# The head variance's inverse root as one Pool power, in place of a VectorE reciprocal and a ScalarE square root

**Profiler page.** How to read it: one execution, slowest core, us unless ns; L and a number is a source line. 1 busy time by engine, 2 the same in 40 slices (tenths; PEclk the granted TensorE clock), 3 DMA queues, 4 the chain that set the end, 5 groups by cost and what they waited for, 6 DMA issues and landing times.

```text
span 618.9 us, 7090 instructions
## 1 busy us (share of the span) xinstructions
PE 487.2 (79%) x2168; PEld 301.9 (49%) x2168; DVE 411.7 (67%) x764; ACT 230.6 (37%) x405; POOL 244.4 (39%) x256
## 2 busy tenths in 40 slices
PE   1797457799679889899688889799687886578973
PEld 0232004436356566436356655455366664257972
DVE  3446995973389966883499948853799917426741
ACT  3033022345433446065423345172433432365531
POOL 1032552132256640248166630546366610254442
PEclk9979557799988998799899999799789987699986
DMA  9302000101000010002100011012000000000000
GB/s 325 129 1 51 1 5 30 38 1 51 0 1 1 1 57 1 34 19 68 34 2 1 1 56 34 0 41 78 0 0 0 0 17 34 1 34 1 1 2 34
DMA packets 9356, 18.30 MB, mean 30 GB/s; under 512 B 1328, under 2 KB 5744, under 8 KB 9328
## 3 DMA queue, kind: packets, MB, share of 16 engines
q1 hardware_dynamic: 8240, 14.56, 7.2%
q10 hardware_dynamic: 1088, 3.41, 1.5%
HBM read 12.72 MB, written 2.10 MB: 24 GB/s over the span
## 4 chain that ended last, share of the span: by engine, by line
PE 38%; issue 26%; DVE 15%; POOL 15%; ACT 3%; DMA 1%; POOLq 1%; SPq 0%; DVEq 0%; ACTq 0%
PE bank L926 15%; PE bank L936 11%; POOL xm L351 9%; POOL SA L345 4%; DVE SA L696 4%; PE bank L1128 3%; PE bank L1013 2%; PE bank L947 2%; DVE SA L691 2%; PE bank L919 1%; DMA rowt<-rows 1%; PE bank L1121 1%; DVE tj L676 1%; DVE xm L725 1%; ACT qd L585 1%
## 5 line engine op out<-in xcount | busy, mean ns | idle before, releaser
L345 POOL TENSOR_TENSOR SA<-SA,rT 128x512 f32<-128x512 f32 x64 | 81.3, 1271 | 111.8 <-DVE SA L696 111.8
L696 DVE TENSOR_TENSOR_SCAN SA<-wS,SA 128x512 f32<-128x512 f32 x64 | 90.5, 1413 | 2.5
L992 PE MATMUL bank<-kd,qd 128*128 128x256 f32 x256 | 75.3, 421 | 17.7 <-ACT qd L585 12.7
L1013 PE MATMUL bank<-Vd,xm 128*128 128x18 f32 x512 | 67.2, 265 | 27.2 <-DVE On L739 26.8
L464 ACT ACTIVATE xm<-xm 128x512 f32<-128x512 f32 x64 | 40.3, 630 | 124.3 <-POOL xm L351 124.3
L1013 PEld LDWEIGHTS bank<-Vd,xm 128*128 128x128 f32 x512 | 63.9, 195 | 45.6 <-issue 40.9
L351 POOL TENSOR_TENSOR xm<-xm,nmx 128x512 f32<-128x512 f32 x64 | 66.6, 1041 | 36.6 <-DVE nmx L730 35.2
L926 PE MATMUL bank<-xm,Wt 128*128 128x512 f32 (+1 forms) x144 | 67.6, 610 | 2.5 <-DVE tj L676 2.5
L329 POOL TENSOR_TENSOR xm<-tj,xs 128x512 f32<-128x512 f32 x24 | 27.7, 1176 | 104.6 <-DVE tj L676 82.7
L992 PEld LDWEIGHTS bank<-kd,qd 128*128 128x128 f32 x256 | 51.5, 209 | 30.6 <-ACT qd L585 18.1
L725 DVE TENSOR_TENSOR xm<-bank,mt 128x512 f32<-128x512 f32 x64 | 43.0, 673 | 25.8 <-PE bank L992 25.8
(11 more groups left out here) (126 smaller groups left out, 764.1 us busy)
## 6 DMA issues: line engine op xcount, KB each, us to landing
xt<-x SPq DMA_DIRECT2D x5, 512.0 KB, 3.4
ct<-ctxT SPq DMA_DIRECT2D x4, 512.0 KB, 3.2
hid<-x SPq DMA_DIRECT2D x4, 512.0 KB, 3.4
Wt<-wpack ACTq DMA_DIRECT2D x1, 1856.0 KB, 12.3
out<-x SPq DMA_DIRECT2D x3, 512.0 KB, 2.6
Wt<-wpack ACTq DMA_DIRECT2D x1, 1024.0 KB, 7.7
mt<-mask SPq DMA_DIRECT2D x8, 128.0 KB, 2.7
xn<-sx SPq DMA_DIRECT2D x8, 128.0 KB, 3.0
```

Source lines behind the costliest of these rows:

```text
L345: eng.tensor_tensor(at, at, rT[:, (t // Q) % 2, :, :], MUL).then_inc(q_pr, 1)
L696: eng.tensor_tensor_scan(at.rearrange(fl), wS[:, h, :, :].rearrange(fl), at.rearrange(fl), 0.0, MUL, ADD).then_inc(d_sc, 1)
L992: m = mm(bank[SCB[t % 2]][:, 256 * i:256 * i + 256], qd[:, h, bb, 2 * i:2 * i + 2, :].rearrange("p g l -> p (g l)"), kd[:, h, bb, :, :].re ...
L1013: m = mm(bank[OB][:, 18 * i:18 * i + 18], PTs[:, t % 2, 2 * i:2 * i + 2, :].rearrange("p k s -> p (k s)"), Vd[:, bb, 2 * h + i % 2, :, :]. ...
```

**Timings so far.**

| what | value |
|---|---|
| time, median of 3 runs | 621.74 us (620.78 to 624.87) |
| the profiled execution | 620.68 us, span 618.9 us |
| TensorE products, busy | 487.2 us (79%) |
| VectorE, busy | 411.7 us (67%) |
| Pool, busy | 244.4 us (39%) |
| ScalarE, busy | 230.6 us (37%) |
| mean granted TensorE clock | 0.887 of full speed |
| VectorE reciprocal vi, line 772 | 4 times, 0.95 us each |
| ScalarE root rg, line 516 | 4 times, 0.31 us each |
| a table load of ScalarE ahead of line 516, and one ahead of the tanh of line 520 | 1.28 us each |
| Pool product of 128 x 512, line 345 | 64 times, 1.27 us each |

**Computes.**

```
_, out = jax.lax.scan(step, s0, rkvw)            # the state and its reading
og = out.reshape(b, l, h, s_)                    # s_ = 8
m = og.mean(-1, keepdims=True)
va = ((og - m) ** 2).mean(-1, keepdims=True)
og = ((og - m) / jnp.sqrt(va + 1e-05)).reshape(b, l, e) * gn_w + gn_b
x1 = x + og * g @ Wo.T
xc = _ln(x1, ln2_w, ln2_b)
...
return x1 + rr * (kk @ Wfv.T)                    # then the cross attention
```

**Patch.** VectorE still writes vs, the variance plus the epsilon. Pool then raises vs to the power -0.5 straight into rg, with a broadcast column of the constant -0.5 as the exponent. This is the first thing that Pool does in part one. The tile vi and two semaphores go, and the spread waits for Pool. VectorE's add to vs now waits for the previous group's power.

```diff
-        vi = sb("vi", [P, P])
...
+            def head_rstd(g):
+
+                pool.wait_ge(d_vs, g + 1)
+                pool.wait_ge(p_sp, g)
+                eng.tensor_tensor(rg[:, :], vs[:, :], mhalf[:, 0:1].to_broadcast([P, P]), ALU.pow).then_inc(q_rg, 1)
+
...
             def part_one(a, c, f):
 
+                if c is not None:
+                    head_rstd(c)
                 if a is not None:
                     add_mixes(a, 0, 6)
                 if c is not None:
...
-                if c is not None:
-                    act.wait_ge(d_vi, c + 1)
-                    act.wait_ge(p_sp, c)
-                    eng.activation(rg[:, :], vi[:, :], ACT.Sqrt).then_inc(a_sd, 1)
...
                 if c is not None:
                     dve.wait_ge(p_var, c + 1)
+                    dve.wait_ge(q_rg, c)
                     eng.tensor_scalar(vs[:, :], bank[VAR][:, 0:P], 1e-5, None, ADD).then_inc(d_vs, 1)
-                    dve.wait_ge(d_vs, c + 1)
-                    dve.wait_ge(a_sd, c)
-                    eng.reciprocal(vi[:, :], vs[:, :]).then_inc(d_vi, 1)
...
                 if c is not None:
-                    pe.wait_ge(a_sd, c + 1)
+                    pe.wait_ge(q_rg, c + 1)
                     pe.wait_ge(d_V, c * 4 + 4)
```

More of the change, by code:

```diff
@@ L206, in xattn_kernel @@
             sem, "p_vr d_ss d_s0 a_s0 d_a d_sc q_pr p_rd a_oc a_sq d_ws d_wv".split())
-        (p_var, d_vs, d_vi, a_sd, p_sp, d_t1, d_t2, d_og, p_wo, d_x1, d_mixc, p_fk, a_rk, a_kk, p_fr, a_tr, p_fv, d_y1,
+        (p_var, d_vs, q_rg, p_sp, d_t1, d_t2, d_og, p_wo, d_x1, d_mixc, p_fk, a_rk, a_kk, p_fr, a_tr, p_fv, d_y1,
          d_hid, q_hb, p_hT, a_hT, ld_h, p_q, a_qd, p_K, d_kd, a_kd, p_V, d_V) = map(sem, (
-             "p_var d_vs d_vi a_sd p_sp d_t1 d_t2 d_og p_wo d_x1 d_mixc p_fk a_rk a_kk p_fr a_tr p_fv d_y1 "
+             "p_var d_vs q_rg p_sp d_t1 d_t2 d_og p_wo d_x1 d_mixc p_fk a_rk a_kk p_fr a_tr p_fv d_y1 "
              "d_hid q_hb p_hT a_hT ld_h p_q a_qd p_K d_kd a_kd p_V d_V").split())
```

**Effect.** Run time went up by 8.5%.

The changed kernel takes 674.58 us (673.19 to 675.57), against 621.26 us before in the same comparison: 53.3 us more, ratio 1.0848 with a 95% interval of 1.0796 to 1.0901. The forecast was 683 us with a range of 662 to 703. The profiled execution has a span of 673.8 us, 54.9 us more than before. Times are medians, while a ratio and its interval come from the single runs and leave out one slow run of the kernel before (947.6 us, one of the 13 behind the experiments), so a ratio can differ by some tenths of a per cent from that of the medians.

The account below looks back on a forecast made before the run. The prediction took a chain through TensorE and VectorE to bound the head of part one. Spreads late by 2 x 13.8 + 16.6 + 16.9 = 61 us, over 621.7, gave 683 us, 8 times in 10 between 662 and 703.

Parts of the forecast that it names:

- The old root had slack: Head of part one: rg stands 1.7 us after vs begins, TensorE reaches the spread only 5.4 to 8.5 us after it.
- What was taken away is worth next to nothing: VectorE's reciprocal, ScalarE's root and table loads in each stage: only the reciprocal is near the path, 1 us at most.
- The length of the power: Pool's power over 128 columns in part one: about 22 us, from 170 ns a column.
- that cost is the same at 128 columns as at 4: Pool's power: 170 to 181 ns a column; strongest counter-case, cost falling steeply over wide tiles, under 5 us, about 620 us.
- nearly nothing behind it can run ahead: Work behind the late spread in each stage: lateness adds nearly in full, 2 x 13.8 + 16.6 + 16.9 = 61 us.

**Why the prediction was right, and where its terms were off.**

The main cause of the 53.3 us is the length of one Pool instruction in front of TensorE. The power over 128 x 128 takes 20.7 us, four times, while TensorE needs its result 5.4 to 8.5 us after its input vs, the variance plus the epsilon, begins to be written. There TensorE starts the products that spread the root over the channels, called the spread below. With that power exchanged for a product of the same tile on the same engine (0.40 us) and all else of the change kept, the kernel took 620.49 us, and the kernel before 620.86 us.

**The old root had slack.** Forecast and right: the root rg was ready long before it was used. In the trace before, rg stood 1.6 to 1.7 us after vs began, and the spread began 5.7, 8.5, 8.5 and 5.4 us after vs began. In the last stage the 5.4 us were read as the time at which TensorE gets there. It was there 1.8 us earlier and stood for Vd, a tile that VectorE writes; the slack against the root is the same.

**What was taken away is worth next to nothing.** The reciprocal and the old root with its table loads were forecast to be worth at most 1 us a stage, and that is right. ScalarE's busy time fell from 230.6 to 219.2 us: four roots of 0.31 us and eight table loads of 1.28 us make 11.5 us. VectorE's fell from 411.7 to 407.9 us. With the product in place of the power, the spread of the last stage began 4.5 us after vs instead of 5.4 us, as VectorE had Vd ready sooner; the time of 620.49 against 620.86 us shows no gain beyond its noise. The page "ScalarE: Activation LUTs" of the Trainium skill (section "What ACT_TABLE_LOAD costs") puts a load at about 1283 ns, as this trace does, and adds a drain of about 1380 ns. In the trace before, the root ends at 376.07 us, the load runs from 376.08 to 377.36 us and the tanh starts at 377.38 us, so this trace shows no such drain.

**The length of the power.** The forecast drew a line through the powers of 2 and 4 columns, 706 and 1069 ns, shaded it to 170 ns a column, and gave 22 us. It is 20.7 us: 10.5 us over 64 columns, 20.7 us over 128, so 159 ns a column all the way. This term was 6% too large, 1.3 us a stage, and with hand-overs between the engines that took 0.1 to 0.3 us more than forecast the spreads are late by 56.9 us in all instead of 61.1. Two tiny instructions were enough because they differ by the cost of columns alone, and because that cost is the same at 128 columns as at 4. No row of the trace before showed the second; the forecast took it for likely, and it held. The page "GPSIMD Engine Reference" of the Trainium skill (section 3.1) has Pool about twice as slow as VectorE in ordinary two-input work. This trace agrees, with 1.27 us on Pool for a product of 128 x 512 and 0.69 us for a sum of that size on VectorE. The power is of another kind. Per column it is some 70 times a product: 159 ns against 2.3 ns, from 0.40 us for 128 columns and 1.27 us for 512. Had the power been an ordinary operation, as long as the 0.40 us product, nothing would have been lost.

**The forecast's step "nearly nothing behind it can run ahead".** Slightly off. After each late spread the stretch to the next vs was 0.8, 1.0 and 2.4 us shorter than before. A part is seen in the trace: in the first three stages VectorE had done its first mixes of the token shift while TensorE stood, so it took the spread up 2.1 us after its start instead of 2.9 us, and the output weights' products began 5.6 to 5.7 us after the spread instead of 6.3 us. The remainder was not traced. The same stretches moved by -1.5, +1.7 and -1.8 us with the product, where nothing was late, and by -2.7, -0.8 and -2.6 us with the power over half the columns.

**TensorE's clock.** One might fear that TensorE, made to stand, comes back slower and adds to the loss. It does come back slower, but before the change the clock had fallen after the spread as well. The windows of the third stage of the changed kernel (window: length, busy us and instructions of PE, PEld, DVE, ACT, POOL, then granted clock, DMA share, GB/s), from the start of the power to the end of the output weights' products:

```profile
402.40:409.30 6.90, 6.90 (x26) 3.71 (x24) 4.46 (x9) 3.84 (x6) 6.90 (x1) 1.00 0.00 0
409.30:423.20 13.90, 1.12 (x5) 0.29 (x4) 3.49 (x5) 0.00 (x0) 13.80 (x1) 0.62 0.11 38
423.20:425.30 2.10, 2.07 (x11) 1.85 (x11) 0.00 (x0) 0.00 (x0) 0.00 (x0) 0.50 0.00 0
425.30:429.00 3.70, 3.70 (x9) 1.17 (x9) 3.66 (x7) 0.00 (x0) 0.00 (x0) 0.50 0.00 0
429.00:435.40 6.40, 6.40 (x23) 4.88 (x23) 5.28 (x9) 0.00 (x0) 3.49 (x3) 0.67 0.00 0
```

And the same of the kernel before, from the spread on:

```profile
382.90:384.10 1.20, 1.20 (x13) 1.08 (x14) 1.08 (x2) 0.00 (x0) 0.00 (x0) 1.00 0.33 75
384.10:389.20 5.10, 2.12 (x8) 0.46 (x8) 5.07 (x10) 0.00 (x0) 0.00 (x0) 0.80 0.24 85
389.20:395.30 6.10, 6.09 (x19) 4.72 (x19) 4.90 (x8) 0.00 (x0) 3.49 (x3) 0.60 0.00 0
```

At the lower level, 1.2 GHz (0.50), the spread takes 2.07 us instead of 1.16 us. From the spread to the end of those products, though, the changed kernel takes 11.5 us (423.23 to 434.77) and the kernel before 12.4 us (382.88 to 395.29): there too TensorE had stood, 2.9 us for VectorE's scaling, and the granted clock behind that wait was 0.60. In the first and second stage the same stretch is 3.4 and 1.8 us shorter than before. In the last stage the clock does cost something. The output weights' products there, before and in the changed kernel:

```profile
520.24 5.43 PE L936 MATMUL bank<-Wt,sq 128*128 128x256 f32 x16 [3.49 <-DVE sq L801]
...
574.95 6.21 PE L937 MATMUL bank<-Wt,sq 128*128 128x256 f32 x16 [3.49 <-DVE sq L802]
```

At a granted clock of 0.59 instead of 0.68 they take 0.8 us longer, and they begin 5.6 us after the spread instead of 4.6 us, so the stretch is 1.7 us longer. All that lies outside the late spreads comes to 2.0 us less than before, so whatever the clock cost, the savings outweighed it. What the kernel would have taken at the old clock was not measured.

**A second cost stood behind the first.** The forecast dealt with TensorE's wait alone. With the old root kept and the power run beside it into a tile that nobody reads, the kernel still took 642.2 us, 21.3 us more than before. Some 19 us of it lie in the first three stages, where VectorE's waits for Pool's mixes grew from 5.6 to 25.2 us, and 2.3 us in the last, where the root of the next layer norm stood behind the power on Pool. In the changed kernel this cost is hidden inside the longer wait: Pool's first mix begins 6.3 us after the spread begins, when the power is long over. Making TensorE ask for rg later would therefore probably not have been enough; this was not tried.

**What to carry to other kernels.**

Cost an operation on the engine where it is to run, from instructions of that very operation: two small sizes give the cost per column, and a product of the same shape (0.40 us here) says nothing of a power (20.7 us). Set the result beside the slack, which is the time from the input to the moment when the consumer could begin, and not the old operation's length. The power over half the columns cost 12 us and over all of them 53 us, because each stage forgives the first 5.4 to 8.5 us. Ask also who queues behind the long instruction on its own engine: even a result that nobody reads cost 21 us.

**What the runs showed of the hardware.**

Pool's power on float32 is linear from 2 to 128 columns at about 0.16 us a column of 128 partitions (0.71 us for 2, 1.07 us for 4, 10.5 us for 64, 20.7 us for 128), and the four powers of 128 columns agree within 0.02 us. A product of the same 128 x 128 tile with the same broadcast operand takes 0.40 us.
